# Attention stage: the output-bias add moved from GpSimd to VectorE

## The chip, the cores and the metric

The kernel runs on one core of a Trainium2 chip. The metric is the device time of one execution in microseconds; lower is better. A core has five engines with queues of their own: PE (TensorE), DVE (VectorE), ACT (ScalarE), POOL (GpSimd) and SP (SyncE, which here issues DMAs). They synchronise through semaphores: an instruction increments one when it is done, and another engine's `wait_ge` holds that engine's queue until a count is reached.

## The reference

The input x has 8 batches of 512 rows with 256 features. Three blocks follow one another, each on top of the residual:

```python
x = x + 0.5 * ffn(layernorm(x))        # 8 experts, each row goes to its best one
x = x + attn(layernorm(x))             # 16 heads, a feature map exp(x R - x.x/2), no softmax over rows
x = x + 0.5 * ffn(layernorm(x))        # the same experts and weights again
```

`ffn` picks one expert per row (softmax gate, capacity 640 rows for each expert), applies relu(x w1 + b1) w2 + b2 and scales by the gate. `attn` makes q, k and v, takes kv = sum over the rows of k' v, divides q' kv by the sum of q', and ends with `out @ Wo.T + bo`. The vector bo, 256 numbers that are the same for all rows, is what the change is about.

## The kernel before, in words

All matrix products split each float32 operand into a high and a low float16 part and add up three products. The whole program has three stages, two expert stages (8 experts each) with the attention stage between them. The attention stage lies between about 318 and 551 us of the profiled span, and is the only one that the change touches.

The attention stage goes through the 8 batches (NBAT = 8) in a software pipeline of ten steps, r = 0 to 9. Every engine runs a function `attend(n, h, r)` once for each step (here n = r). Steps 3 to 6 are a hardware loop, the others are written out. A step works on several batches at once:

- "early" (r = 0 to 7): batch r gets its transposed normalised rows, its q, k and v, and its feature maps.
- "late" (r = 1 to 8): batch r-1 gets kv, the output per head, the output projection, and its new residual rows, which are the sum of the projection and of `xb`. Those rows are then normalised for the second expert stage.
- "placed" (r = 2 to 9): batch r-2 gets its gate and its slots, and POOL scatters its rows to the experts' slots with four indirect DMAs (L526).
- one batch ahead (r = 0 to 6): the layer norm of batch r+1, in three parts: DVE takes statistics (`norm_stats`, L1239 and L1244), POOL makes the reciprocal root (`norm_rstd`, L577 and L581, into `a_rs`), and DVE makes the shift from both (`norm_shift`, L1251, 4 numbers for each of the 128 partitions, into `a_rs`). ACT then normalises (L698).

`xb` is the tile at issue: `xb[r % 2]` = residual rows `x1[r % 2]` + bo, for all 512 rows of a batch (128 partitions x 1024 float32). It is made by `add_bo` (L571) on POOL in step r and read by DVE in step r+1 at L1327. In the trace `xb` and `vt` show under the name of the tile that they are parts of, `rows_first`, and `x1` as `x`.

The order of POOL's queue in a step is: scatter of batch r-2 (L526), `norm_rstd` of batch r+1 (L577, L581), `add_bo` of batch r (L571), reciprocal root of the new rows of batch r-1 (L508, L510). The order of DVE's queue around the change is: four evacuations of q and k (L1303), the low half of the head output (L1308, waits for ACT), V's evacuation (L1314, waits for PE), `norm_shift` (L1251, waits for POOL's `a_rs`), the new residual rows in two halves (L1327, waits for PE's projection and for `xb`), their statistics (L1027 to L1037), their shift (L1050, waits for POOL's L510), the low half of their transpose (L1044, waits for ACT).

ACT then normalises the new rows (L622, four instructions), takes the two exponentials of k (L738), copies the transposed rows (L633), and copies the transposed k (L745). PE's queue at the same place is: the feature-map products (L982 and L984, four pairs), the transposes of the new rows (L792, wait for L622), the transposes of k (L996, wait for L738), then in the next step the transposes of the next normalised batch (L909) and the kv products (they show as L773 from `rows_first`, and wait for L745).

SP loads x1 of batch n in `load_x1` (L431): it waits until batch n-2 is normalised and until `s_xb` says that the add of batch n-2 has read the old rows, and stands in SP's queue behind the store of finished rows (L437), which waits for L1327. All 8 batches' `xb` count up `s_xb`; `s_bload` says that the bias rows are loaded.

Of the kernel before, what the change touches and what calls it, by code (L numbers as in the profile page):

```python
# [9 lines left out]
ALU = mybir.AluOpType  # L10
# [3 lines left out]
P = 128  # L14
# [13 lines left out]
def macaron_kernel(nc, x, Wq, bq, Wk, bk, Wv, bv, Wo, bo, R, wg, w1, b1, w2, b2, out):  # L28
    NBAT, SEQ, D = x.shape
    E, _, F = w1.shape  # L30
    T = NBAT * SEQ
    KD = D // P
    NJ = SEQ // P
# [15 lines left out]
    with ExitStack() as ctx:  # L49
        def sb(name, shape, dt=F32):  # L50
            return ctx.enter_context(nc.sbuf_tensor(name, shape, dt))

        def sem(name):
            return ctx.enter_context(nc.semaphore(name))

        def sem2(name):
            return [sem(f"{name}_even"), sem(f"{name}_odd")]
# [27 lines left out]
        bo_sb = sb("bo_sb", [P, 1, D])  # L85
# [53 lines left out]
        x1 = [sb(f"x1_{i}", [P, NJ, D]) for i in range(2)]  # L139
# [29 lines left out]
        def in_rows(block):  # L169
            return spare_rows[:, block * NJ * D:(block + 1) * NJ * D]  # L170
# [4 lines left out]
        xb = [in_rows(6 + i).rearrange("p (j d) -> p j d", j=NJ) for i in range(2)]  # L175
# [11 lines left out]
        def tok_banks(b):  # L187
            return ps[:, b:b + 2, :].rearrange("p b (j d) -> p (b j) d", d=D)
# [7 lines left out]
        s_bload = sem("s_bload")  # L196
# [10 lines left out]
        s_x2 = sem("s_x2")  # L207
# [56 lines left out]
        s_ax = sem2("s_ax")  # L264
        s_ax_first = [sem(f"s_ax_first{i}") for i in range(2)]
# [6 lines left out]
        s_xb = sem("s_xb")  # L272
# [199 lines left out]
        def _(pool):  # L472
# [32 lines left out]
            def route_rstd(n, h, r):  # L505
                at = route_mv(r)[:, :, 1:2]
                pool.wait_ge(s_rvar, n + 1)
                pool.tensor_tensor(at, at, eps[:, :, None], ALU.add).then_inc(s_rve, 1)  # L508
                pool.wait_ge(s_rve, n + 1)
                pool.tensor_tensor(route_rows(r)[:, :, RSTD:RSTD + 1], at, exponent[:, :, None],  # L510
                                   ALU.pow).then_inc(s_rrs, 1)

            def route_scatter(n, h, r):
                ph = r // NBAT
                pool.wait_ge(s_fill[ph], 16)
                pool.wait_ge(s_ridx, n + 1)
                pool.wait_ge(s_rgate, n + 1)
                if r >= NBAT:
                    pool.wait_ge(s_rid, n - NBAT + 1)
                else:  # L520
                    pool.wait_ge(s_rid_first, 1)
                pool.wait_ge(s_rsh, n + 1)
                pool.sem_inc(s_scatter_go, 1)  # L523
                for j in range(NJ):
                    landed = s_rscat_first if ph == 0 else s_rscat[r % 2]
                    pool.indirect_dma_start(routed[ph], bass.IndirectOffsetOnAxis(ap=route_idx(r)[:, j:j + 1], axis=0),  # L526
                                            route_rows(r)[:, j, :], None, bounds_check=SLOTS - 1,
                                            oob_is_err=False).then_inc(landed, 16)
# [31 lines left out]
            steps(pool, 0, 0, E - 2, E, slots_out)  # L560


            def add_bo(n, h, r):
                if r == 0:
                    for q in s_ax_first:
                        pool.wait_ge(q, 16)
                else:
                    pool.wait_ge(s_ax[r % 2], 16 * (h + r % 2))
                if r >= 2:
                    pool.wait_ge(s_x2, 2 * (n - 1))  # L570
                pool.tensor_tensor(xb[r % 2][:, :, :], x1[r % 2][:, :, :],  # L571
                                   bo_sb[:, :, :].to_broadcast([P, NJ, D]), ALU.add).then_inc(s_xb, 1)

            def norm_rstd(n, h, r):
                at = a_mv[:, :, 1:2]
                pool.wait_ge(s_avar, n + 1)
                pool.tensor_tensor(at, at, eps[:, :, None], ALU.add).then_inc(s_ave, 1)  # L577
                pool.wait_ge(s_ave, n + 1)
                if r >= 1:
                    pool.wait_ge(s_axn, NJ * n)  # L580
                pool.tensor_tensor(a_rs[:, :, 1:2], at, exponent[:, :, None], ALU.pow).then_inc(s_ars, 1)  # L581

            def attend(n, h, r):
                hb = h - 1 if r % 2 == 0 else h
                if r >= 2:
                    route_scatter(NBAT + n - 2, NBAT // 2 + h - 1, NBAT + r - 2)
                if r < NBAT - 1:
                    norm_rstd(n + 1, h, r + 1)
                if r < NBAT:
                    add_bo(n, h, r)  # L590
                if 1 <= r <= NBAT:
                    route_rstd(NBAT + n - 1, NBAT // 2 + hb, NBAT + r - 1)

            pool.wait_ge(s_bload, 48)
            norm_rstd(0, 0, 0)
            steps(pool, 0, 3, NBAT - 1, NBAT + 2, attend)
            w2_high(E, E // 2, E)
            for q in s_keep:
# [414 lines left out]
        def _(dve):  # L1013
# [240 lines left out]
            def attend(n, h, r):  # L1254
# [50 lines left out]
                if late:  # L1305
                    for k in range(KD):
                        dve.wait_ge(s_ohi, KD * b + k + 1)
                        nc.vector.tensor_tensor(oT_lo[:, k, :], ps[:, k, :], oT_hi[:, k, :],  # L1308
                                                ALU.subtract).then_inc(s_olo, 1)
                if early:  # L1310
                    dve.wait_ge(s_vps, n + 1)
                    if r >= 2:
                        dve.wait_ge(s_kvps, n - 1)
                    nc.vector.scalar_tensor_tensor(out=vt[r % 2][:, :, :], in0=tok_banks(2), scalar=1.0 / W_SCALE,  # L1314
                                                   in1=bv_sb[:, :, :].to_broadcast([P, NJ, D]),
                                                   op0=ALU.mult, op1=ALU.add).then_inc(s_v, 1)
# [22 lines left out]
            norm_stats(0, 0, 0)  # L1339
            norm_shift(0, 0, 0)  # L1340
            steps(dve, 0, 3, NBAT - 1, NBAT + 2, attend)
            for k in range(KD):
                w1_low(E, E // 2, E, k)
# [30 lines left out]
```

## Time and profile before

| what | value |
|---|---|
| time, median of 3 runs (lowest, highest) | 822.49 us (821.98, 824.91) |
| span of the profiled execution, first to last instruction | 821.1 us |
| profiled execution's own time around that span | not given apart from the span |
| PE busy | 728.9 us, 89% of the span |
| DVE busy | 516.3 us, 63% |
| ACT busy | 367.8 us, 45% |
| POOL busy | 286.3 us, 35% |
| mean granted TensorE clock | 0.962 of full speed |
| share of the chain that ended last: PE, DVE, issue, POOL, ACT, DMA | 56, 18, 10, 6, 5, 3% |

The median of the runs lies 1.4 us above the span. "Busy" counts the time in which at least one instruction of the engine runs. The chain is followed back from the last instruction, each time to what released it. "Issue" in the chain is time in which the engine waited for nothing that the profile shows.

### The profile page before, as it was taken

To read this page: it belongs to the slowest core of one execution; us is meant where nothing else is said; L and a number is where in the kernel's file an instruction comes from. 1 tells how busy PE (TensorE), PEld (TensorE's weight loads), DVE (VectorE), ACT (ScalarE), POOL (GpSimd) and SP (SyncE) were. 2 spreads that over 40 slices of the span, in tenths; PEclk is the share of its full clock that TensorE was granted. 3 is DMA by queue.
4 is the path that set the end of the run, shared out by engine and by line. 5 is a ranking of instruction groups with operands and counts; after the bars stand their busy time and mean duration, and the time that the engine had idled before them with its cause. 6 is when DMAs were issued, how large, how long until landed. Compare 5 with 4: busy or idle time off the path is not lost.

```text
span 821.1 us, 15467 instructions
## 1 busy us (share of the span) xinstructions
PE 728.9 (89%) x5695; PEld 544.0 (66%) x5695; DVE 516.3 (63%) x1166; ACT 367.8 (45%) x591; POOL 286.3 (35%) x253
## 2 busy tenths in 40 slices
PE   3557799999999998999999999987899999999994
PEld 2442588787777875567557665763587787777873
DVE  4890567757766753366668666744567757766751
ACT  3740545633744550434453354332535633744550
POOL 3377233352343232302143134314132352343232
PEclk9559899999999999999999999998999999999998
DMA  9972993332433003511120110011332341433000
GB/s 306 344 243 104 325 347 137 123 137 79 138 104 107 20 9 132 176 37 43 53 78 14 51 51 32 27 37 42 117 98 104 114 143 51 137 113 115 8 1 0
DMA packets 63657, 88.21 MB, mean 107 GB/s; under 512 B 5485, under 2 KB 56049, under 8 KB 63416
## 3 DMA queue, kind: packets, MB, share of 16 engines
q1 hardware_dynamic: 56696, 74.05, 27.3%
q0 software_dynamic: 6912, 13.51, 4.8%
q8 instruction: 31, 0.51, 0.3%
q14 instruction: 18, 0.15, 0.1%
HBM read 59.20 MB, written 38.04 MB: 118 GB/s over the span
## 4 chain that ended last, share of the span: by engine, by line
PE 56%; DVE 18%; issue 10%; POOL 6%; ACT 5%; DMA 3%; SPq 0%; POOLq 0%; DVEq 0%; ACTq 0%
PE ps L865 18%; PE ps L879 17%; PE ps L884 9%; PE ps L773 6%; POOL routed L526 3%; DVE w_lo L1178 3%; DVE xs L1163 2%; DVE r_st L1027 2%; DVE arena L1192 1%; PE ps L984 1%; PE ps L982 1%; ACT r_xn_both L622 1%; ACT rows_first L745 1%; DVE arena L1290 1%; ACT r_xn_both L678 1%
## 5 line engine op out<-in xcount | busy, mean ns | idle before, releaser
L678 ACT ACTIVATE arena<-ps,b_cols 128x640 f16<-128x640 f32 x128 | 101.7, 794 | 197.8 <-PE ps L865 118.0
L1192 DVE TENSOR_TENSOR arena<-r_xn_both,arena 128x640 f16<-128x640 f32 x128 | 123.6, 980 | 67.5 <-ACT r_xn_both L678 67.5
L865 PE MATMUL ps<-xT_hi,w_hi 128*128 128x320 f16 x512 | 111.4, 299 | 0.3 <-DVE xT_lo L1186 0.3
L865 PE MATMUL ps<-xT_hi,w_lo 128*128 128x320 f16 x512 | 111.4, 299 | 0.0
L865 PE MATMUL ps<-xT_lo,w_hi 128*128 128x320 f16 x512 | 111.4, 299 | 0.0
L678 ACT ACTIVATE r_xn_both<-ps,b_cols 128x640 f32<-128x640 f32 x128 | 101.1, 790 | 0.0
L879 PE MATMUL ps<-w_hi,arena 128*128 128x256 f16 x640 | 83.1, 273 | 15.6 <-DVE w_lo L1178 13.0
L551 POOL DMA_INDIRECT out_dram<-y_rows,y_idx x40 | 41.2, 1029 | 152.7 <-DVE y_rows L1207 129.5
L551 POOL DMA_INDIRECT x_rows<-y_rows,y_idx x40 | 41.1, 1027 | 152.5 <-DVE y_rows L1207 129.8
L541 POOL TENSOR_SCALAR w_hi<-w_sb 128x1024 f16<-128x1024 f32 x32 | 88.6, 2799 | 0.3
L1201 DVE SCALAR_TENSOR_TENSOR y_b<-ps,b_sb 128x256 f32<-128x256 f32 x80 | 34.0, 425 | 78.8 <-PE ps L884 78.8
L884 PE MATMUL ps<-w_hi,arena 128*128 128x256 f16 x640 | 83.0, 273 | 0.0
L879 PE MATMUL ps<-w_lo,arena 128*128 128x256 f16 x640 | 83.0, 273 | 0.0
L879 PEld LDWEIGHTS ps<-w_hi,arena 128*128 128x128 f16 x640 | 61.3, 98 | 26.4 <-issue 15.0
L526 POOL DMA_INDIRECT routed<-rows,r_idx x32 | 31.8, 994 | 122.3 <-DVE r_idx L1118 84.8
L879 PEld LDWEIGHTS ps<-w_lo,arena 128*128 128x128 f16 x640 | 62.6, 98 | 7.3
L884 PEld LDWEIGHTS ps<-w_hi,arena 128*128 128x128 f16 x640 | 62.6, 98 | 7.3
L865 PEld LDWEIGHTS ps<-xT_hi,w_lo 128*128 128x128 f16 x512 | 50.1, 98 | 19.5
L865 PEld LDWEIGHTS ps<-xT_lo,w_hi 128*128 128x128 f16 x512 | 50.0, 98 | 19.5
L865 PEld LDWEIGHTS ps<-xT_hi,w_hi 128*128 128x128 f16 x512 | 49.9, 98 | 19.6 <-issue 0.8
L780 PE MATMUL ps<-wT_hi 128*128 128x512 f16 x190 | 45.7, 400 | 5.4 <-POOLq L523 4.2
L1163 DVE TENSOR_SCALAR xs<-xe 128x256 f32<-128x256 f32 x80 | 29.6, 438 | 29.4 <-DMA xe<-routed 29.4
(157 smaller groups left out, 1278.0 us busy)
## 6 DMA issues: line engine op xcount, KB each, us to landing
w_sb<-in_L_ffn_w_dram SPq DMA_DIRECT2D x32, 1024.0 KB, 6.2
routed<-filler SPq DMA_DIRECT2D x2, 5200.0 KB, 29.4
xe<-routed SPq DMA_DIRECT2D x14, 650.0 KB, 4.2
rows_first<-in_L_attn_x_dram SPq DMA_DIRECT2D x8, 512.0 KB, 8.0
out_dram<-rows SPq DMA_DIRECT2D x8, 512.0 KB, 3.1
x<-x_rows SPq DMA_DIRECT2D x7, 512.0 KB, 4.5
b_sb<-in_L_ffn_b_dram SPq DMA_DIRECT2D x1, 1024.0 KB
xe<-routed SPq DMA_DIRECT2D x2, 390.0 KB, 3.5
```

The source lines that it names most:

```text
L526: pool.indirect_dma_start(routed[ph], bass.IndirectOffsetOnAxis(ap=route_idx(r)[:, j:j + 1], axis=0), route_rows(r)[:, j, :], None, bounds ...
L541: nc.gpsimd.tensor_scalar(w2_hi[:, i * FM // 2:(i + 1) * FM // 2, :], w2_sb[r % 2][:, i * FM // 2:(i + 1) * FM // 2, :], W_SCALE, None, AL ...
L551: pool.indirect_dma_start(after_ffn[ph], bass.IndirectOffsetOnAxis(ap=y_idx[r % 2][:, s:s + 1], axis=0), y_rows[r % 2][:, s, :], None, bou ...
L678: nc.scalar.activation(dst.rearrange("p (a t) -> p a t", a=2), ps[:, b:b + 2, 0:HALF], ACT.Relu, scale=H_SCALE / W_SCALE, bias=b1_cols[:, ...
L773: mm = nc.tensor.matmul(dst, stationary, moving, start=(i == 0), stop=(i == len(pairs) - 1))
L780: nc.tensor.matmul(ps[:, bank, :], wT_hi[:, 0, 0, 0:P], wT_hi[:, 0, :, :].rearrange("p k d -> p (k d)"), start=True, stop=True)
L865: mm = nc.tensor.matmul(ps[:, b + a, 0:HALF], w_part[:, k, m * P:(m + 1) * P], x_part[:, k, a * HALF:(a + 1) * HALF], start=(k == 0 and i ...
L879: nc.tensor.matmul(ps[:, b, 0:D], hT_hi[:, m, s * P:(s + 1) * P], w_part[:, m, :], start=(m == 0 and w_part is w2_hi), stop=False)
L884: mm = nc.tensor.matmul(ps[:, b, 0:D], hT_lo[:, m, s * P:(s + 1) * P], w2_hi[:, m, :], start=False, stop=(m == FM - 1))
L1163: nc.vector.tensor_scalar(xs[:, s, :], at[:, s, 0:D], at[:, s, RSTD:RSTD + 1], at[:, s, SHIFT:SHIFT + 1], ALU.mult, ALU.add).then_inc(s_xs, 1)
L1192: nc.vector.tensor_tensor(hT_lo[:, m, :], h_full[:, m % 2, :], hT_hi[:, m, :], ALU.subtract).then_inc(s_hlo, 1)
L1201: nc.vector.scalar_tensor_tensor(out=y_b[:, q, :], in0=ps[:, 4 + q, 0:D], scalar=1.0 / (H_SCALE * W_SCALE), in1=b2_sb[:, bass.ds(n - (r // ...
```

## The change

POOL loses `add_bo` with its waits, and its one wait for the bias rows. DVE gets the same add, ahead of V's evacuation, with one wait on a count that DVE itself drives. DVE has taken statistics of the same x1 rows one step earlier, and has waited for the bias rows in the first stage. Operands, shape and result tile stay as they are, and `s_xb` is still counted up by the add.

```diff
-            def add_bo(n, h, r):
-                if r == 0:
-                    for q in s_ax_first:
-                        pool.wait_ge(q, 16)
-                else:
-                    pool.wait_ge(s_ax[r % 2], 16 * (h + r % 2))
-                if r >= 2:
-                    pool.wait_ge(s_x2, 2 * (n - 1))
-                pool.tensor_tensor(xb[r % 2][:, :, :], x1[r % 2][:, :, :],
-                                   bo_sb[:, :, :].to_broadcast([P, NJ, D]), ALU.add).then_inc(s_xb, 1)
...
                 if r < NBAT - 1:
                     norm_rstd(n + 1, h, r + 1)
-                if r < NBAT:
-                    add_bo(n, h, r)
                 if 1 <= r <= NBAT:
                     route_rstd(NBAT + n - 1, NBAT // 2 + hb, NBAT + r - 1)
 
-            pool.wait_ge(s_bload, 48)
             norm_rstd(0, 0, 0)
...
                         nc.vector.tensor_tensor(oT_lo[:, k, :], ps[:, k, :], oT_hi[:, k, :],
                                                 ALU.subtract).then_inc(s_olo, 1)
                 if early:
+                    if r >= 2:
+                        dve.wait_ge(s_x2, 2 * (n - 1))
+                    nc.vector.tensor_tensor(xb[r % 2][:, :, :], x1[r % 2][:, :, :],
+                                            bo_sb[:, :, :].to_broadcast([P, NJ, D]), ALU.add).then_inc(s_xb, 1)
                     dve.wait_ge(s_vps, n + 1)
                     if r >= 2:
                         dve.wait_ge(s_kvps, n - 1)
```

## Rows read from the trace of the kernel before

**Rows 1.** Windows, step 4: us; PE, PEld, DVE, ACT, POOL busy; clock; DMA.

```profile
440.64:468.97 28.33, 26.82 (x190) 18.03 (x189) 19.55 (x57) 12.43 (x24) 8.78 (x10) 1.00 0.15 48
```

**Rows 2.** Chain that ended last, in order of time, step 4: start, us, what.

```profile
444.54 0.98 POOL routed L526
...
445.94 1.03 POOL a_rs L581
...
447.24 1.98 issue
449.23 1.27 DVE rows L1327 x2
...
454.49 1.57 ACT r_xn_both L622 x3
...
458.21 1.02 ACT rows_first L745
```

**Rows 3.** Timeline of POOL, step 4: start, us, instruction.

```profile
446.94 2.33 POOL L571 TENSOR_TENSOR rows_first<-x,bo_sb 128x1024 f32<-128x1024 f32 x1
```

**Rows 4.** Timeline of DVE, step 4; in brackets its idle time before, and who ended it.

```profile
442.99 1.29 DVE L1308 TENSOR_TENSOR arena<-ps,arena 128x512 f16<-128x512 f32 x2 [0.64 <-ACT arena L716]
444.92 1.23 DVE L1314 SCALAR_TENSOR_TENSOR rows_first<-ps,bv_sb 128x1024 f32<-128x1024 f32 x1 [0.64 <-PE ps L773]
447.08 2.22 DVE L1251 SCALAR_TENSOR_TENSOR a_rs<-a_mv,a_rs 128x4 f32<-128x4 f32 x1 [0.94 <-POOL a_rs L581]
```

**Rows 5.** Line L1251, all 8 steps that have it: ns min/median/max, first and last start.

```profile
L1251 DVE SCALAR_TENSOR_TENSOR a_rs<-a_mv,a_rs x8: 153/2221/2317, 326.4 to 503.6; 128x4 f32<-128x4 f32 x8
```

**Rows 6.** Timeline of DVE, step 1, where L571 had ended long before.

```profile
362.34 1.23 DVE L1314 SCALAR_TENSOR_TENSOR rows_first<-ps,bv_sb 128x1024 f32<-128x1024 f32 x1 [0.71 <-PE ps L773]
363.48 0.15 DVE L1251 SCALAR_TENSOR_TENSOR a_rs<-a_mv,a_rs 128x4 f32<-128x4 f32 x1
363.72 0.69 DVE L1327 SCALAR_TENSOR_TENSOR rows<-ps,rows_first 128x512 f32<-128x512 f32 x1
364.96 0.69 DVE L1327 SCALAR_TENSOR_TENSOR rows<-ps,rows_first 128x512 f32<-128x512 f32 x1 [0.55 <-PE ps L773]
```

**Rows 7.** Timeline of PE, end of step 1: last feature-map pair to kv products.

```profile
370.77 1.02 PE L984 MATMUL ps<-arena,minus_half_head 128*128 128x512 f32 x2
371.63 1.04 PE L792 MATMUL ps<-ident,r_xn_both 128*128 128x128 f32 x8
...
374.75 2.05 PE L773 MATMUL ps<-rows_first 128*128 128x128 f32 x16 [0.30 <-ACT rows_first L745]
```

**Rows 8.** Timeline of PE, the same stretch in step 3.

```profile
425.37 1.02 PE L984 MATMUL ps<-arena,minus_half_head 128*128 128x512 f32 x2
...
431.07 2.05 PE L773 MATMUL ps<-rows_first 128*128 128x128 f32 x16 [0.23 <-ACT rows_first L745]
```

**Rows 9.** Timeline of PE, the same stretch in step 4.

```profile
453.35 1.02 PE L984 MATMUL ps<-arena,minus_half_head 128*128 128x512 f32 x2
454.64 1.92 PE L792 MATMUL ps<-ident,r_xn_both 128*128 128x128 f32 x8 [0.27 <-ACT r_xn_both L622]
...
459.27 2.05 PE L773 MATMUL ps<-rows_first 128*128 128x128 f32 x16 [0.23 <-ACT rows_first L745]
```

**Rows 10.** Line L1171 (two float32/float16 SBUF inputs on DVE): ns min/median/max.

```profile
L1171 DVE SCALAR_TENSOR_TENSOR w_lo<-w_sb,w_hi x32: 1217/1218/1226, 60.9 to 779.9; 128x1024 f16<-128x1024 f32 x32
```

**Rows 11.** Timeline of all engines, second expert stage: L1171 beside an indirect DMA.

```profile
603.49 1.22 DVE L1171 SCALAR_TENSOR_TENSOR w_lo<-w_sb,w_hi 128x1024 f16<-128x1024 f32 x1
...
604.45 1.10 POOL L551 DMA_INDIRECT out_dram<-y_rows,y_idx  x1 [1.37 <-DVE y_rows L1207]
```

**Rows 12.** Timeline of DVE, step 0 to step 1.

```profile
336.60 0.75 DVE L1303 TENSOR_SCALAR w_raw<-ps,qk_bias 128x512 f32<-128x512 f32 x1 [0.54 <-PE ps L773]
...
351.02 0.42 DVE L1265 TENSOR_TENSOR kv<-ps,same_head 128x256 f32<-128x256 f32 x1 [8.66 <-PE ps L773]
```

**Rows 13.** Line L431, the loads of x1: us from issue to landing.

```profile
DMA to landing us min/median/max: 3.9/4.5/6.3
```

## The prediction

> **What bounds the kernel now.** I read the windows of the attention stage first, cut at the first scatter of each step. Step 4 takes 28.33 us, of which PE is busy 26.82, at a granted clock of 1.00, the 2.4 GHz level [rows 1]: PE sets the pace, with little idle time of its own by this view. Then I read the chain of waits inside that step [rows 2], which says where PE is held: the chain goes through POOL's last scatter, `a_rs`, the new rows L1327, L622 and L745, and comes back to PE at the kv products. In that chain stands 1.98 us of "issue" directly ahead of L1327, a stretch in which DVE waits for nothing that the chain can name. DVE's timeline names it: L1251, an instruction on four numbers per partition, lasts 2.22 us, from 447.08 to 449.30 [rows 4]. POOL's `add_bo` runs from 446.94 to 449.27 [rows 3]. The small instruction starts just behind the add and ends with it. In step 1, where the add had ended long before, it takes 0.15 us [rows 6], and over all eight steps the shortest is 0.153 and the median 2.221 [rows 5]: three free ones (steps "before 0", 0 and 1) and five held ones, those of steps 2 to 6. So the add costs the chain about 2 us in each of five steps, though POOL itself has time to spare.
>
> The Trainium skill has a rule for this in SBUF — State Buffer, section Who interferes with whom: a VectorE instruction with two SBUF inputs and a GpSimd instruction that reads SBUF share one read interface, the first to issue holds it, and the other blocks fully. The trace agrees, with 2.22 us against 2.33 [rows 3, 4].
>
> **The change part by part.** *The add leaves POOL.* L1251 falls from 2.22 us to the 0.15 of step 1. There L1327 starts 0.24 us behind the start of L1251 [rows 6]; in step 4 it starts at 449.23 [rows 2], 2.15 behind 447.08 [rows 4]. So the new rows come 2.15 - 0.24 = 1.91 us earlier in each of the five steps. In steps 0 and 1 L1251 is free already, and step 7 has no L1251: nothing there.
>
> *The add comes to DVE.* The trace has no such instruction on DVE. The nearest is L1171, two SBUF inputs of the same 1024 elements, at 1.22 us [rows 10]. V's evacuation L1314, at 1.23 [rows 4], is about as long. A shorter add, down to nothing, would win nothing more, as it lies in idle time (next); from above, POOL's own 2.33 [rows 3] is the bound. I take 1.22, as number of inputs, elements and engine are the same. In step 4 L1308 ends at 444.28. DVE then idles 0.64 until PE has V, and 0.94 after L1314 until POOL has `a_rs` [rows 4], 1.58 in all. The add runs from 444.28 to 445.50, V's evacuation starts 0.58 late and ends at 446.73, still ahead of 447.08. All 1.22 us lie in idle time, with 0.36 to spare; without that cover 1.22 would stand in the chain in place of 1.91, so the gain would be 0.7 a step. At the upper bound, 2.33, the add would overrun by 0.75 and leave 1.16 a step. V itself has time: its reader, the kv products, starts at 459.27 [rows 9].
>
> *Steps 1 and 7.* In step 1 the idle time ahead of L1314 is 0.71 [rows 6], so V's evacuation comes 0.5 us late, and the first half of L1327 as well. The second half waited 0.55 us for PE, and absorbs it. Step 7 has the same order without `norm_shift`; I take nothing there either.
>
> *The waits and SP's queue.* The wait on `s_x2` is for DVE's own work of the step before, and free. `s_xb` now comes later in step 0: DVE is free at 337.35 [rows 12], the add ends at 338.6, and only then may SP load the third batch. That lands 3.9 to 6.3 us later [rows 13], by 345. Its statistics take about 2 us, and DVE idles until 351.02 [rows 12]; POOL's `a_rs` for it is not wanted before 363.48 [rows 6]. Cost: nothing, with 4 us to spare. In later steps the load stands in SP's queue behind the store that waits for L1327, so it moves forward with its reader; the add is over ahead of that.
>
> *What POOL's scatter feels.* The add runs beside the last scatter of step 4, which starts at 444.54 [rows 2]. In the second expert stage L1171 ran from 603.49 to 604.71, and the indirect DMA that started inside it took 1.10 us [rows 11] against 0.98 [rows 2], while L1171 kept its 1.22. Bounds: 0 and 0.12 us a step, ahead of `a_rs`. I take 0, since PE is late next (below) and takes most of it.
>
> *What PE makes of it.* The gain ends where PE is no longer waiting. Step 1 shows that state, as L1251 is free there: from its last L984 to the kv products 374.75 - 370.77 = 3.98 us pass [rows 7]. In step 3 they are 431.07 - 425.37 = 5.70 [rows 8], in step 4 459.27 - 453.35 = 5.92 [rows 9]. Steps 2 and 5 are like step 3, step 6 is like step 4. PE can give back 1.72 in three steps and 1.94 in two; DVE offers 1.91. The smaller of both: 3 x 1.72 + 2 x 1.91 = 9.0 us. What is late next is PE itself, through L984, L792, L996, with ACT's L633 and L745. The rest of a step is hung on the kv products and moves with them.
>
> **Sum.** The profiled span is 821.1 and would be 812.1. The median of the runs is 1.4 above the span, which I leave as it is: 822.5 - 9.0 = 813.5 us.
>
> **The rivals.** *PE gives back less.* By PE's busy time alone a step has 28.33 - 26.82 = 1.51 us to give [rows 1], five times 7.5: 815.0. Against it: the eight transposes L792 count as 1.92 us busy in step 4 and as 1.04 in step 1 [rows 7, 9], so waits hide in the busy time.
>
> *The add holds the scatter.* If the last scatter can't start while the add reads, it starts at 445.50 and not at 444.54, 0.96 late, and `a_rs` and L1251 with it. The gain is 1.91 - 0.96 = 0.95 a step, five times 4.8: 817.7. Against it: the 1.10 us of [rows 11]. The rule of the Trainium skill in SBUF — State Buffer, Who interferes with whom, would give this if the indirect DMA counts as a GpSimd instruction that reads SBUF.
>
> *Slower: the scatter holds the add.* The same contest the other way round, at the same place: DVE's add finds POOL at work, and starts only when POOL is through L581, at 446.97 [rows 2]. Then it ends at 448.19, V's evacuation at 449.42, and L1327 starts at 449.66, 0.43 later than now: five times 2.2, and 824.7. It decides from a hold of 0.36 + 1.91 = 2.3 us on. Against it: the narrow spread of L1171, 1.217 to 1.226 over 32 [rows 10], one of them beside an indirect DMA [rows 11].
>
> *The stall is not the add's.* If L1251 stays at 2.2 us, nothing is won, and the add's 1.22 are covered: 822.5. Against it: start and end of both [rows 3, 4].
>
> **How the numbers follow.** Forecast 0.78; PE gives back less 0.08; the add holds the scatter 0.07; the scatter holds the add 0.04; the stall stays 0.03. Half a per cent, about what a measurement of this kernel can tell from no change, is 4.1 us. The first three cases are faster by more: 0.93. The last two are mostly within it: 0.05, and 0.02 is left for a hold that is longer than worked out. The range begins at 811.5, with the whole 2.22 - 0.15 in each step (10.4 us, and the lowest run 0.5 below the median), and goes to 817.0, past PE's case and the add's upper bound (5 x 1.16 = 5.8: 816.7), short of the full hold of the scatter.
>
> **What would show it.** Right: no L1251 above 0.2 us; the add on DVE at about 1.22 us, straight behind L1308; L1314 half a microsecond later against L1308; `issue` gone ahead of L1327; 4.0 us from the last L984 to the kv products in steps 2 to 6; those steps at about 26.5 us; everything outside the attention stage as long as before. Wrong: an add above 1.6 us, a last scatter well above 1.1 or starting late, or DVE waiting for x1 in step 2 or later.

## The result, and the profile after

The kernel after takes 818.93 us (median of 4 runs, 817.02 to 819.71), beside 823.39 for the kernel before (821.98 to 824.91): a ratio of 0.9946, with a 95% interval of 0.9926 to 0.9966. In a second measurement the same kernel took 817.3 us beside 822.6, a ratio of 0.9933 (0.9913 to 0.9954). So the change is worth some 5 us, not the 9.0 that were forecast, and both medians lie above the top of the stated range.

What was forecast for VectorE is there. All lines behind the change have new numbers: the norm shift is L1237, the add L1299, V's evacuation L1304, the new rows L1317. Each line on its own, in the kernel after (ns min/median/max):

```profile
L1237 DVE SCALAR_TENSOR_TENSOR a_rs<-a_mv,a_rs x8: 151/164/166, 327.2 to 502.4; 128x4 f32<-128x4 f32 x8
```

```profile
L1299 DVE TENSOR_TENSOR rows_first<-x,bo_sb x8: 1212/1214/1216, 339.4 to 525.7; 128x1024 f32<-128x1024 f32 x8
```

The norm shift is free in all eight steps (its maximum was 2.317 [rows 5]), and the add takes 1.21 us where 1.22 had been assumed. The new cost stands on POOL. This is POOL's timeline in step 3 of the kernel after: four scatters, then `norm_rstd`.

```profile
413.18 1.04 POOL L526 DMA_INDIRECT routed<-rows,r_idx  x1 [15.22 <-DVE r_idx L1104]
414.53 0.98 POOL L526 DMA_INDIRECT routed<-rows,r_idx  x1 [0.30 <-issue]
415.81 0.98 POOL L526 DMA_INDIRECT routed<-rows,r_idx  x1 [0.30 <-issue]
417.10 1.94 POOL L526 DMA_INDIRECT routed<-rows,r_idx  x1 [0.30 <-issue]
419.05 0.22 POOL L566 TENSOR_TENSOR a_mv<-a_mv,eps 128x4 f32<-128x4 f32 x1
419.44 1.04 POOL L570 TENSOR_TENSOR a_rs<-a_mv,exponent 128x4 f32<-128x4 f32 x1 [0.17 <-POOL a_mv L566]
```

And DVE's timeline of the same stretch:

```profile
412.20 2.76 DVE L1289 TENSOR_SCALAR w_raw<-ps,qk_bias 128x512 f32<-128x512 f32 x4
415.77 1.29 DVE L1294 TENSOR_TENSOR arena<-ps,arena 128x512 f16<-128x512 f32 x2 [0.82 <-ACT arena L702]
416.98 1.21 DVE L1299 TENSOR_TENSOR rows_first<-x,bo_sb 128x1024 f32<-128x1024 f32 x1
418.11 1.22 DVE L1304 SCALAR_TENSOR_TENSOR rows_first<-ps,bv_sb 128x1024 f32<-128x1024 f32 x1
420.61 0.17 DVE L1237 SCALAR_TENSOR_TENSOR a_rs<-a_mv,a_rs 128x4 f32<-128x4 f32 x1 [1.28 <-POOL a_rs L570]
420.90 1.29 DVE L1317 SCALAR_TENSOR_TENSOR rows<-ps,rows_first 128x512 f32<-128x512 f32 x2
```

The last scatter of the step takes 1.94 us in place of 0.98 [rows 2]. It starts at 417.10, 0.12 behind the start of the add, and ends at 419.04, 0.85 behind the end of the add (416.98 + 1.21 = 418.19). `norm_rstd` stands behind it in POOL's queue, so `a_rs` comes about 1 us late, and DVE, which had 0.71 us of idle time ahead of the norm shift in this step before (0.94 in step 4 [rows 4]), now has 1.28. Steps 2, 4 and 6, where the scatter starts 0.34 to 0.35 us behind the start of the add, show 1.72 us; steps 3 and 5 show 1.94 and 1.96.

The chain of waits of the kernel after goes through that scatter. Step 3, in order of time (start, us, what):

```profile
417.10 1.94 POOL routed L526
...
419.45 1.05 POOL a_rs L570
...
420.90 1.29 DVE rows L1317 x2
...
424.42 1.02 POOL rows L510
...
426.18 1.03 ACT r_xn_both L608 x2
...
427.65 1.06 ACT arena L724 x2
...
428.76 1.10 PE ps L982 x8
```

The 1.98 us of "issue" ahead of the new rows [rows 2] are gone, and about half of what they cost has come back as a longer scatter. On PE, the stretch from the last feature-map pair to the kv products is 430.95 - 426.13 = 4.82 us, between the 5.70 of [rows 8] and the 3.98 of [rows 7]:

```profile
426.13 1.02 PE L970 MATMUL ps<-arena,minus_half_head 128*128 128x512 f32 x2
426.99 1.25 PE L778 MATMUL ps<-ident,r_xn_both 128*128 128x128 f32 x8
428.76 1.09 PE L982 MATMUL ps<-ident,arena 128*128 128x128 f32 x8 [0.53 <-ACT arena L724]
429.69 1.04 PE L895 MATMUL ps<-ident,a_xn 128*128 128x128 f32 x8
430.95 1.27 PE L759 MATMUL ps<-rows_first 128*128 128x128 f32 x9 [0.23 <-ACT rows_first L731]
```

For the sum I use one stretch that holds all five affected steps: from the first scatter of step 2 to the first scatter of step 7. It ran from 384.17 to 525.22 before, 141.05 us, and from 386.33 to 522.10 after, 135.77: a gain of 5.28 us, step by step 1.41, 0.87, 0.95, 0.86 and 1.19. A second execution of the kernel after gave 135.77 again.

The span of this execution fell by only 3.1 us, from 821.1 to 818.0, since step 2 begins 2.16 us later than before. Of these, 0.72 are there when the first norm shift starts (327.16, against 326.44 before), ahead of all the work that the change moves. The windows show a part of the rest; columns as in [rows 1]. After:

```profile
329.00:334.00 5.00, 4.95 (x16) 2.07 (x17) 1.46 (x5) 1.51 (x3) 1.22 (x2) 0.66 1.06 378
```

The second execution of the same kernel:

```profile
329.00:334.00 5.00, 4.94 (x24) 2.09 (x23) 2.29 (x4) 1.68 (x3) 1.06 (x2) 1.00 1.04 372
```

In the first one PE was granted 0.66 on average in these 5 us of step 0: 1.00 until 329.8, 0.50 from 330 to 333, which is the lower level of 1.2 GHz, and 1.00 again from 333.5. It got through 16 products where the second got through 24 at 1.00. Ahead of the fall PE had been busy for 1.74 of the 3 us from 326 to 329, in the second execution for 1.81. The second execution has a span of 815.6, 5.5 below the kernel before, and the same stretch of 135.77.

### The profile page after: what moved, and what is told of

It is laid out like the page before. It is cut to its first block, busy times and chain, and to the rows that moved or that the text cites. A ratio compares the mean times of both kernels' runs of the same rounds, so it can differ in the third digit from the quotient of the medians.

```text
span 818.0 us, 15457 instructions
## 1 busy us (share of the span) xinstructions
PE 727.4 (89%) x5695; PEld 544.5 (67%) x5695; DVE 514.0 (63%) x1174; ACT 368.7 (45%) x591; POOL 272.9 (33%) x245
## 4 chain that ended last, share of the span: by engine, by line
PE 57%; DVE 18%; issue 9%; POOL 7%; ACT 5%; DMA 3%; SPq 0%; POOLq 0%; DVEq 0%; ACTq 0%
PE ps L851 18%; PE ps L865 17%; PE ps L870 9%; PE ps L759 6%; POOL routed L526 4%; DVE w_lo L1164 3%; DVE xs L1149 2%; DVE r_st L1013 2%; DVE arena L1178 1%; PE ps L970 1%; PE ps L968 1%; ACT rows_first L731 1%; DVE arena L1276 1%; ACT r_xn_both L608 1%; ACT r_xn_both L664 1%
## 5 line engine op out<-in xcount | busy, mean ns | idle before, releaser
L526 POOL DMA_INDIRECT routed<-rows,r_idx x32 | 36.8, 1150 | 122.2 <-DVE r_idx L1104 84.8
L766 PE MATMUL ps<-wT_hi 128*128 128x512 f16 x190 | 49.5, 424 | 5.4 <-POOLq L523 4.2
```

The lines of the kernel that those rows point to most:

```text
L766: nc.tensor.matmul(ps[:, bank, :], wT_hi[:, 0, 0, 0:P], wT_hi[:, 0, :, :].rearrange("p k d -> p (k d)"), start=True, stop=True)
```

## The experiments

Three theories were set against each other. **Hold:** the last scatter of a step can't finish while a DVE instruction with two SBUF inputs runs beside it. **DVE work:** a microsecond more in DVE's queue ahead of V costs by itself. **Clock:** the shortfall lies around step 0 and not in the steps. The versions e3 to e6 were executed once each, so they are compared by the stretch and not by their times.

### e1: the add stays on POOL, ahead of the scatter

```diff
             def attend(n, h, r):
...
+                if 2 <= r < NBAT:
+                    pool.wait_ge(s_rsh, NBAT + n - 1)
+                    add_bo(n, h, r)
                 if r >= 2:
                     route_scatter(NBAT + n - 2, NBAT // 2 + h - 1, NBAT + r - 2)
                 if r < NBAT - 1:
                     norm_rstd(n + 1, h, r + 1)
-                if r < NBAT:
+                if r < 2:
                     add_bo(n, h, r)
```

This starts from the kernel before; DVE gets nothing.

> The add stays on POOL and goes ahead of the scatter of its step, behind a wait for the shift of the new rows (L1050), into POOL's idle stretch of some 15 us; steps 0 and 1 as before. Measure: the stretch from the first scatter of step 2 to that of step 7 (141.1 us before, 135.8 with the add on DVE). Theory 1, hold: the shortfall is the last indirect DMA of steps 2 to 6 (1.72 to 1.96 us after, 0.98 before), which can't finish while a DVE instruction with two SBUF inputs runs. Here nothing runs beside it: it takes 0.98, the norm shift 0.17, the stretch is 132 (+-1), the time some 9 us below the kernel before. Theory 2, DVE work: what costs is a microsecond more in DVE's queue there; here it is gone as well, so 132. Theory 3, clock: the shortfall lies in the granted clock around step 0 and not in the steps; then the stretch stays near 135.8.

Measured: 813.26 us (811.79 to 815.94, 6 runs) beside 823.12 (11 runs), a ratio of 0.989 (0.9872 to 0.9908). The stretch is 131.92 us, from 383.01 to 514.93. POOL's timeline, step 3 and the add for step 4:

```profile
413.25 0.98 POOL L526 DMA_INDIRECT routed<-rows,r_idx  x1 [0.31 <-issue]
414.24 0.23 POOL L577 TENSOR_TENSOR a_mv<-a_mv,eps 128x4 f32<-128x4 f32 x1
414.63 1.04 POOL L581 TENSOR_TENSOR a_rs<-a_mv,exponent 128x4 f32<-128x4 f32 x1 [0.17 <-POOL a_mv L577]
419.33 0.20 POOL L508 TENSOR_TENSOR r_mv<-r_mv,eps 128x4 f32<-128x4 f32 x1 [3.65 <-DVE r_mv L1040]
419.61 1.01 POOL L510 TENSOR_TENSOR rows<-r_mv,exponent 128x4 f32<-128x4 f32 x1
420.98 2.36 POOL L571 TENSOR_TENSOR rows_first<-x,bo_sb 128x1024 f32<-128x1024 f32 x1 [0.37 <-DVE rows L1053]
```

The scatter takes 0.98 us, the norm shift 0.16, and the add, as long as ever at 2.36 us, lies where nobody wants POOL. PE:

```profile
422.43 1.02 PE L987 MATMUL ps<-arena,minus_half_head 128*128 128x512 f32 x2
423.28 1.04 PE L795 MATMUL ps<-ident,r_xn_both 128*128 128x128 f32 x8
424.16 1.07 PE L999 MATMUL ps<-ident,arena 128*128 128x128 f32 x8
425.06 1.04 PE L912 MATMUL ps<-ident,a_xn 128*128 128x128 f32 x8
426.40 2.05 PE L776 MATMUL ps<-rows_first 128*128 128x128 f32 x16 [0.30 <-ACT rows_first L748]
```

From the last pair to the kv products 3.97 us pass, the 3.98 of [rows 7], and the transposes of k no longer wait for ACT. The stretch is 9.13 us shorter than before. The clock theory falls with it: without the hold the missing microseconds come back inside the steps. This version is faster than both kernels.

### e2: the add on DVE, ahead of the q and k evacuations

```diff
                 if early:
+                    if r >= 2:
+                        dve.wait_ge(s_x2, 2 * (n - 1))
+                    nc.vector.tensor_tensor(xb[r % 2][:, :, :], x1[r % 2][:, :, :],
+                                            bo_sb[:, :, :].to_broadcast([P, NJ, D]), ALU.add).then_inc(s_xb, 1)
                     for i, c in enumerate(QK_ORDER):
                         dve.wait_ge(s_qkps, 2 * KD * n + i + 1)
```

with the same lines taken away ahead of V's evacuation.

> The add stays on DVE and goes ahead of the four evacuations of q and k, where POOL is about to start its first scatter and not its last. Theory 1, hold: the last indirect DMA is back at 0.98; the first may end 0.1 us later, as the add ends when that DMA is just under way; the head's low half comes up to 0.6 us later and PE's projection 0.15; stretch from step 2 to step 7 132 to 133.5 us, time 7 to 9 us below the kernel before. Theory 2, DVE work: the microsecond more in DVE's queue ahead of V costs as much here as it did behind: 135 to 137. Theory 3, clock: 135.8.

Measured: 815.1 us (812.14 to 815.76, 6 runs), a ratio of 0.9898 (0.9882 to 0.9914); stretch 132.30 us. The last scatter takes 0.97 to 0.98 in every step, and the first one, which the add now touches, 1.05 to 1.18. Step 3, DVE and then POOL:

```profile
410.72 1.23 DVE L1287 TENSOR_TENSOR rows_first<-x,bo_sb 128x1024 f32<-128x1024 f32 x1
```

```profile
411.77 1.09 POOL L526 DMA_INDIRECT routed<-rows,r_idx  x1 [15.46 <-DVE r_idx L1104]
```

The add ends at 411.95, when the scatter is 0.18 us old; the first scatter of a step lasts 1.04 without the add, too. An add of full length on DVE thus costs next to nothing when only its end meets the start of a scatter; the DVE-work theory expected 135 to 137.

### e3: half of the add

```diff
-                    nc.vector.tensor_tensor(xb[r % 2][:, :, :], x1[r % 2][:, :, :],
-                                            bo_sb[:, :, :].to_broadcast([P, NJ, D]), ALU.add).then_inc(s_xb, 1)
+                    nc.vector.tensor_tensor(xb[r % 2][:, 0:NJ // 2, :], x1[r % 2][:, 0:NJ // 2, :],
+                                            bo_sb[:, :, :].to_broadcast([P, NJ // 2, D]), ALU.add).then_inc(s_xb, 1)
```

> The add on DVE at the place of the change, but for half of its elements (512 of 1024 in each partition); the other half of the sum is left out, so that xb holds old values there. Theory 1, hold: the add takes about 0.68, and the last indirect DMA ends 0.84 behind it (as in the kernel after, where the add ended 0.84 before it): 1.2 us in steps 2, 4 and 6 and 1.4 in steps 3 and 5, in place of 1.72 and 1.96; stretch from step 2 to step 7 about 133.1 us. Theory 2b, a fixed price of any two-input instruction beside the DMA: the DMA stays at 1.7 to 1.96, stretch 135.8.

Measured: 815.57 us in one run; last scatters of 1.18, 1.42, 1.18, 1.44 and 1.20 us in steps 2 to 6; stretch 133.22. Step 3, DVE and then POOL:

```profile
415.04 0.68 DVE L1299 TENSOR_TENSOR rows_first<-x,bo_sb 128x512 f32<-128x512 f32 x1
```

```profile
415.15 1.42 POOL L526 DMA_INDIRECT routed<-rows,r_idx  x1 [0.30 <-issue]
```

The scatter ends at 416.57, 0.85 behind the end of the shorter add (415.72). The hold follows the length of the add, as worked out; a fixed price falls.

### e4: no add at all

```diff
-                    if r >= 2:
-                        dve.wait_ge(s_x2, 2 * (n - 1))
-                    nc.vector.tensor_tensor(xb[r % 2][:, :, :], x1[r % 2][:, :, :],
-                                            bo_sb[:, :, :].to_broadcast([P, NJ, D]), ALU.add).then_inc(s_xb, 1)
+                    dve.sem_inc(s_xb, 1)
```

> The add is on neither engine: it is left out, xb holds old values, and DVE only counts up the semaphore. This is the removal alone. Theory 1, hold: last indirect DMA 0.98, stretch from step 2 to step 7 within 0.4 of the 131.9 of the add on POOL ahead of the scatter, since DVE's 1.22 us fit into its idle time. If DVE's microsecond costs anything of its own, the stretch is shorter here than with one-input work in its place (132.4) by more than 0.5.

Measured: 812.45 us in one run, last scatters of 0.97 to 0.98, stretch 132.22. e1 with all of the add on POOL (131.92) and e2 with all of it on DVE (132.30) are within 0.3 us of this. The removal alone is worth 8.8 us of the stretch, and either engine can do the add free of charge, to that accuracy, if it does it at another time.

### e5: work with one SBUF input in place of the add

```diff
-                    nc.vector.tensor_tensor(xb[r % 2][:, :, :], x1[r % 2][:, :, :],
-                                            bo_sb[:, :, :].to_broadcast([P, NJ, D]), ALU.add).then_inc(s_xb, 1)
+                    for j in range(NJ):
+                        ins = nc.vector.bn_stats(scr[:, j, :], x1[r % 2][:, j, :])
+                    ins.then_inc(s_xb, 1)
```

> In place of the add DVE takes row statistics of the same x1 rows into a tile of their own: four instructions with one SBUF input each, about 1.4 us together, at the same place; the add of the output bias is left out, so xb holds old values. Theory 1, hold: one input doesn't hold the indirect DMA: the last one takes 0.98 to 1.0, the stretch from step 2 to step 7 is 132 to 133 us although DVE is busy longer than with the add. Theory 2, DVE work: the stretch is 135.8 or more, as DVE is busy longer than with the add, whatever its inputs.

Measured: 814.44 us in one run, stretch 132.43. Step 3, DVE and then POOL:

```profile
413.08 1.39 DVE L1301 BATCH_NORM_STATS2 scr<-x 128x6 f32<-128x256 f32 x4
```

```profile
413.23 0.97 POOL L527 DMA_INDIRECT routed<-rows,r_idx  x1 [0.30 <-issue]
```

DVE is busy for longer than with the add, at the same place and beside the same scatter, and the scatter takes its 0.97 us. So DVE's time as such does not cost. By itself this run is a weak test of the inputs: each of the four instructions lasts only some 0.41 us, and if a hold lasts for one instruction, as e6 shows, the scatter would have taken about 1.1.

The timelines of the kernel after hold the stronger test. L1294 has two inputs as well, but one of them, `ps`, in PSUM. Its first instruction runs from 415.77 to 416.46, and the scatter that starts beside it at 415.81 takes 0.98 us, where a hold of the same kind would make it 1.50. Nor is it the output: L1289 writes 512 float32 per partition, like half of the add, from PSUM until 414.96, and the scatter that starts at 414.53 takes 0.98, too. What is left is what the add reads: two inputs, both from SBUF.

### e6: the whole add in two instructions

```diff
-                    nc.vector.tensor_tensor(xb[r % 2][:, :, :], x1[r % 2][:, :, :],
-                                            bo_sb[:, :, :].to_broadcast([P, NJ, D]), ALU.add).then_inc(s_xb, 1)
+                    for i in range(2):
+                        at = slice(2 * i, 2 * i + 2)
+                        ins = nc.vector.tensor_tensor(xb[r % 2][:, at, :], x1[r % 2][:, at, :],
+                                                      bo_sb[:, :, :].to_broadcast([P, 2, D]), ALU.add)
+                    ins.then_inc(s_xb, 1)
```

> The add on DVE at the place of the change, cut into two instructions of 512 elements, all of the work done. If the indirect DMA is held by one instruction and gets in when that ends: the last one takes 1.2 and 1.4 us as with half of the add, and the stretch from step 2 to step 7 is 133 to 133.5. If DVE's second half takes over without a gap, the DMA is held for both: 1.72 to 1.96 and 135.8, as with the add in one piece.

Measured: 815.88 us in one run, last scatters of 1.18 to 1.19 in steps 2, 4 and 6 and 1.42 in steps 3 and 5, stretch 132.98. Step 3, DVE and then POOL:

```profile
415.53 1.28 DVE L1301 TENSOR_TENSOR rows_first<-x,bo_sb 128x512 f32<-128x512 f32 x2
```

```profile
415.63 1.42 POOL L526 DMA_INDIRECT routed<-rows,r_idx  x1 [0.31 <-issue]
```

The two halves take 1.28 us together, without a visible gap, and the scatter ends at 417.05, 0.24 behind both and about 0.85 behind the end of the first (415.53 + 0.68). So the hold is by one instruction, and the second half did not hold the scatter again. Nor did the scatter hold the second half: over all steps the halves last 0.680 to 0.685 us.

### The kernel after once more

> The kernel after, unchanged, for a second profile and more times on one chip with the others. If the 2.2 us that its first profile lost ahead of step 2 came from the granted clock of that execution (0.58 where the kernel before had 1.00), they are not here again, or not in the same place; if they belong to the change, the first scatter of step 2 starts 2 us later than in the kernel before again. The last indirect DMA of steps 2 to 6 takes 1.72 to 1.96 us again and the stretch from the first scatter of step 2 to that of step 7 is 135.8.

Measured: 817.3 us (816.12 to 819.03, 6 runs), ratio as given above; last scatters of 1.69 to 2.00 us; stretch 135.77. The lower clock of step 0 isn't there. e2, e3 and e6, too, have a granted clock of 0.94 between 318 and 345 us, and the kernels before and after (second execution), e1, e4 and e5 have 1.00. All four executions that have it have the add on DVE, but the fall begins ahead of the first add: by 330.0 in the kernel after, whose first add starts at 339.45, and by 329.0 in e2, whose first add starts at 330.95. So the moved work did not cause it there; what decides whether it comes is not shown.

## Why the prediction was wrong, step by step

- **What bounds the kernel, and the stall that goes:** right. The norm shift was held by POOL's add, and with the add gone or moved it takes 0.15 to 0.17 us everywhere.
- **The add's length and its cover on DVE:** right. 1.21 us, in DVE's idle time; e4 shows that it costs DVE nothing.
- **Steps 0, 1 and 7, SP's queue:** right. The third batch's load starts later (x1 lands for DVE at 345.10, against 340.43 when its statistics started before), and DVE still idles 6.16 us afterwards. Step 7 keeps its length, 25.95 us against 25.94, though its scatter is held as well (1.72 us): there is no `norm_rstd` behind it there.
- **What PE makes of it:** right as a ceiling. With the stall gone and nothing beside the scatter the stretch shrinks by 8.83 us (e4, no add) or 9.13 (e1), where 9.0 were worked out.
- **What POOL's scatter feels:** this step failed. It bounded the price by 0 and 0.12 us a step, and took 0, since PE was to absorb most of it. The runs show 0.74 in three steps and about 0.97 in two, 4.2 us together, all of it ahead of `a_rs`. Of that 3.5 to 3.9 arrive in the stretch (135.77 against 132.22 in e4 and 131.92 in e1), so little was absorbed; where the remaining few tenths are taken up is not shown. The prediction had named this as a sign of being wrong: a last scatter well above 1.1.

The row on which the step rested [rows 11] was read in the wrong way. The scatter there begins at 604.45 and L1171 ends at 604.71, so the two overlap by 0.26 us only. The scatter ends at 605.55, 0.84 behind the end of L1171: the same 0.84 to 0.85 as behind the adds above. So it was held there too, until L1171 was done, but L1171 had only 0.26 us left. A price of 0.12 was taken from an overlap of a quarter of a microsecond and put on overlaps of 0.87 to 1.12.

The trace of the kernel before holds a longer overlap that would have shown it, in the first expert stage, with the scatter's own line L526:

```profile
60.89 2.36 DVE L1171 SCALAR_TENSOR_TENSOR w_lo<-w_sb,w_hi 128x1024 f16<-128x1024 f32 x2
61.52 1.44 POOL L526 DMA_INDIRECT routed<-rows_first,idx_first  x1 [0.30 <-issue]
```

The first of the two L1171 ends 1.22 us behind 60.89, at 62.11, and the scatter at 62.96, 0.85 behind it; the scatters ahead of it and behind it take 0.97. With both lines read by their ends, the add's end that the prediction worked out for step 4 (445.50) puts the end of the scatter at 446.35 in place of 445.52: an estimate of 0.83 us a step, 4.2 in five steps.

The rival "the add holds the scatter" had the mechanism, and priced it at 0.96 us a step and 817.7 us: the two medians are 818.93 and 817.3. The scatter does not start late, as that rival had it, but ends late, and in three of the five steps by less (0.74). It was given 0.07. The rule that was quoted for it, from the Trainium skill, SBUF — State Buffer, section Who interferes with whom, says that a VectorE instruction with two SBUF inputs and a GpSimd instruction that reads SBUF exclude one another, and that the first to issue goes first. The trace agrees where POOL's add came first (2.2 us on the norm shift before), and where DVE's add came first, if the indirect DMA counts as a GpSimd instruction that reads SBUF (1.72 to 1.96 us on the scatter after, 0.97 with one input). By that rule one of the two should have waited in e6 as well, where the second half of the add runs beside the scatter that was let in; neither did, and there the measurement decides.

The other rivals fell: nothing held the add itself (1.212 to 1.216 over eight steps), the stall went with the add, and PE gave back what was asked of it (e1, e4).

## What to carry to other kernels

When two engines take turns at something, moving the work from one to the other turns the hold round; first ask when the other engine is idle. Here the add was free on either engine at another time, and the version that does it in POOL's own idle time had the shortest stretch (131.92 us in e1, beside 132.30 in e2; the intervals of their ratios overlap). A price read from two overlapping rows holds only for that overlap: note when each of them ends, not only how long each lasts, and see whether the later end follows the earlier one.

## What the runs showed of the hardware that was not expected

An indirect DMA on POOL's queue that starts while a DVE instruction with two SBUF inputs runs ends 0.84 to 0.85 us behind that instruction's end, for overlaps of 0.26 us (L1171), 0.57 us (half of the add), 0.59 us (L1171 beside L526) and 1.09 us (the whole add), while the DVE instruction keeps its length in each. The first scatter of a step, which takes 1.04 us by itself, ended 0.91 behind the add in e2. Four DVE instructions with one SBUF input, 1.39 us together, left the DMA at 0.97, and so did L1294 with one input in PSUM and one in SBUF, at 0.98. And of two two-input instructions back to back only the first held it, in e6 and with the two L1171 at 60.89: cutting the add in two brought the stretch from 135.77 to 132.98 us with all of the work done. Why the second one neither holds the DMA nor is held by it was not tried.
